# The ragged last memory tile as stacked products in the middle batches, and a reordered tail, in a cross-attention kernel

**Profile.** The page is one execution under the profiler, slowest core; times in us unless marked ns, Lnnn a source line. Parts: engine busy times, 40 slices in busy tenths (PEclk is TensorE's granted clock), DMA queues, the critical chain, the costliest instruction groups (busy, mean ns, idle before and its releaser), DMA issues.

```text
span 544.8 us, 8828 instructions
## 1 busy us (share of the span) xinstructions
PE 536.1 (98%) x2432; PEld 438.8 (81%) x2432; DVE 479.8 (88%) x758; ACT 316.3 (58%) x601; POOL 148.5 (27%) x127
## 2 busy tenths in 40 slices
PE   8999999999999999999999999999999999999994
PEld 7877888888888888888888888888888888888883
DVE  3789959999799997899888997999979999789966
ACT  4676636565474755566365664666546575557523
POOL 0005600154002630046200650015400263004704
PEclk9999999999999999999999999999999999999999
DMA  9964372620575108831277114762068510301033
GB/s 227 270 130 78 93 119 67 108 72 27 137 163 113 59 0 170 176 87 39 79 132 160 62 39 111 158 106 84 12 144 165 113 49 15 120 26 40 1 117 116
DMA packets 184337, 54.25 MB, mean 100 GB/s; under 512 B 161528, under 2 KB 174848, under 8 KB 184320
## 3 DMA queue, kind: packets, MB, share of 16 engines
q1 hardware_dynamic: 183792, 53.52, 42.8%
q10 hardware_dynamic: 528, 0.52, 0.3%
HBM read 45.63 MB, written 8.39 MB: 99 GB/s over the span
## 4 chain that ended last, share of the span: by engine, by line
PE 96%; DMA 1%; DVE 1%; ACT 0%; SPq 0%; issue 0%; POOL 0%; POOLq 0%; ACTq 0%; DVEq 0%
PE bank L364 22%; PE bank L366 22%; PE bank L365 22%; PE bank L548 9%; PE bank L549 9%; PE bank L550 9%; PE bank L569 1%; PE bank L466 1%; DMA mem_raw<-in_ctx_dram 1%; PE bank L583 1%; PE bank L451 1%; PE bank L439 1%; DVE fused L1031 0%; DVE fused L1023 0%; SPq L312 0%; ACT squares_out L738 0%
## 5 line engine op out<-in xcount | busy, mean ns | idle before, releaser
L1185 POOL TENSOR_TENSOR psum_rows<-psum_rows,p_tmp 128x512 f32<-128x512 f32 (+1 forms) x88 | 123.0, 1398 | 71.6 <-ACT p_tmp L711 70.0
L875 DVE TENSOR_TENSOR p_lo<-p_tmp,p_hi 128x512 fp32r<-128x512 f32 (+1 forms) x104 | 92.6, 891 | 5.5 <-ACT p_hi L673 5.4
L1185 POOL TENSOR_TENSOR psum_rows<-p_tmp 128x512 f32<-128x512 f32 x8 | 10.4, 1300 | 276.2 <-ACT p_tmp L711 276.2
L711 ACT ACTIVATE p_tmp<-s 128x512 f32<-128x512 f32 (+1 forms) x104 | 64.5, 626 | 30.5 <-DVE s L916 29.3
L364 PE MATMUL bank<-q_hi,mt_hi 128*128 128x512 f32 (+1 forms) x208 | 81.8, 393 | 0.0
L365 PE MATMUL bank<-q_lo,mt_hi 128*128 128x512 f32 (+1 forms) x208 | 81.2, 390 | 0.0
L366 PE MATMUL bank<-q_hi,mt_lo 128*128 128x512 f32 (+1 forms) x208 | 81.2, 390 | 0.0
L548 PE MATMUL bank<-p_hi,mem_hi 128*128 128x512 f32 (+1 forms) x208 | 81.1, 390 | 0.0
L549 PE MATMUL bank<-p_lo,mem_hi 128*128 128x512 f32 (+1 forms) x208 | 81.0, 390 | 0.0
L550 PE MATMUL bank<-p_hi,mem_lo 128*128 128x512 f32 (+1 forms) x208 | 81.0, 389 | 0.0
L673 ACT ACTIVATE s<-bank 128x512 f32<-128x512 f32 (+1 forms) x104 | 62.0, 596 | 19.3 <-PE bank L366 18.9
(11 more groups left out here) (94 smaller groups left out, 1023.7 us busy)
## 6 DMA issues: line engine op xcount, KB each, us to landing
mem_raw<-in_ctx_dram SPq DMA_DIRECT2D x48, 256.0 KB, 3.0
mem_blocks<-in_ctx_dram SPq DMA_DIRECT2D x64, 136.0 KB
x_again<-in_x_dram SPq DMA_DIRECT2D x32, 256.0 KB, 2.7
out_dram<-fused SPq DMA_DIRECT2D x32, 256.0 KB, 2.1
x_raw<-in_x_dram SPq DMA_DIRECT2D x112, 64.0 KB, 2.0
mem_blocks<-in_ctx_dram SPq DMA_DIRECT2D x56, 64.0 KB, 2.0
x_raw<-in_x_dram SPq DMA_DIRECT2D x4, 256.0 KB, 4.9
gate<-in_L_xattn_W_gate_dram SPq DMA_DIRECT2D x2, 512.0 KB, 6.2
```

The costliest lines, as they stand in the source:

```text
L711: nc.scalar.activation(p_tmp[0:r, t % TMP_RING, :], s[0:r, t, :], ACT.Exp, scale=float(D) ** -0.5).then_inc(exp_done, 1)
L875: return nc.vector.tensor_tensor(dst, src, hi.bitcast(F32), ALU.subtract)
L1185: nc.gpsimd.tensor_tensor(psum_rows[0:r, :], a, p_tmp[0:r, t % TMP_RING, :], ALU.add).then_inc(p_added, 1)
```

**Old kernel.**

| what | value |
|---|---|
| time, median of 3 | 546.85 us (546.77 to 548.07) |
| the profiled execution's own time | 546.85 us |
| its span in the profile | 544.8 us |
| PE busy | 536.1 us, 98% of the span |
| DVE busy | 479.8 us, 88% |
| ACT busy | 316.3 us, 58% |
| POOL busy | 148.5 us, 27% |
| granted TensorE clock | 0.998 |
| PE's share of the chain of waits that ended last | 96% |
| waits of PE on another engine, in the list of waits | one of 1.5 us, at the start |

**Reference program.**

```python
memory_proj = einsum('bme,de->bmd', memory, W_mem)          # 8 x 1601 x 512
scores = einsum('bnd,bmd->bnm', x, memory_proj) / sqrt(512)
attn = softmax(scores, axis=-1)
memory_context = einsum('bnm,bmd->bnd', attn, memory_proj)
gate_input = concatenate([x, memory_context], axis=-1)
gate = sigmoid(einsum('bnf,df->bnd', gate_input, W_gate) + b_gate)
fused = x + gate * memory_context
out = fused * rsqrt(mean(square(fused), -1) + 1e-6) * norm_w
```

**Patch.** In batches 1 to 6 (not in the first and the last) the last memory tile takes four matmuls, two for each half of u, in place of six. The 65-row tile leaves 63 rows of the contraction unused; they are filled with 63 rows of the hi*lo term, and the two rows that are left over go behind the lo*hi term. For this the last tile's memory rows are loaded twice, and SP issues four copies within SBUF in each batch: two rows of mem_hi behind mem_lo, 63 rows of p_lo behind p_hi, 65 rows of p_hi and two rows of p_lo into a new tile `lo_terms`. Three of these wait for the last p_lo, and PE waits for all four.

In the tail the first context's first half is begun before the second halves of the first two gate products, and the output of block 1 on DVE is moved from behind the last block's `scale_by_norm` to ahead of the last block's `gate_ctx`.

```diff
+    BEHIND = P - LAST
+    REST = LAST - BEHIND
+        lo_terms = sb("lo_terms", [P, N], F32R)
+        stacked = sem("stacked")
...
                     sp.dma_start(mem_raw[0:LAST, slot, :], mem[b, (MT - 1) * P : M, :]).then_inc(in_mem[p], 16)
+                    sp.dma_start(mem_raw[LAST:P, slot, :], mem[b, (MT - 1) * P : (MT - 1) * P + BEHIND, :]
+                                 ).then_inc(in_mem[p], 16)
+
+            def stack_last_tile(b):
+                def copy(dst, src):
+                    sp.dma_start(dst.bitcast(F32), src.bitcast(F32)).then_inc(stacked, 16)
+                t, behind = MT - 1, slice(LAST, LAST + REST)
+                sp.wait_ge(mem_has_lo, MP * (b + 1))
+                copy(mem_lo[behind, t, :], mem_hi[BEHIND:LAST, t, :])
+                sp.wait_ge(p_has_lo, MT * (b + 1))
+                copy(p_hi[LAST:P, t, :], p_lo[0:BEHIND, t % LO_RING, :])
+                copy(lo_terms[0:LAST, :], p_hi[0:LAST, t, :])
+                copy(lo_terms[behind, :], p_lo[BEHIND:LAST, t % LO_RING, :])
...
                 if not last:
                     for p in range(RAW_PAIRS):
                         load_mem_again(b + 1, p)
+                    stack_last_tile(b)
                 for j in range(NT):
                     store(b - 1, j)
...
+            def weighted_last_tile(b):
+                t, k = MT - 1, LAST + REST
+                pe.wait_ge(stacked, 64 * b)
+                for c in range(CT):
+                    cs = slice(c * P, (c + 1) * P)
+                    dst = bank[U_BANK + c][:, :]
+                    nc.tensor.matmul(dst, mem_hi[:, t, cs], p_hi[:, t, :], start=False, stop=False)
+                    last = nc.tensor.matmul(dst, mem_lo[0:k, t, cs], lo_terms[0:k, :], start=False, stop=True)
+                    if c == 0:
+                        last.then_inc(pe_u_first, 1)
+                last.then_inc(pe_u, 1)
...
-                    weighted(b, t)
+                    if first or t < MT - 1:
+                        weighted(b, t)
+                    else:
+                        weighted_last_tile(b)
...
-            for c in range(CT):
-                for j in (0, 1):
-                    tail_gate(j, c)
-            context(B - 1, 0, True)
+            for j in (0, 1):
+                tail_gate(j, 0)
+            context(B - 1, 0, True, [0])
+            for j in (0, 1):
+                tail_gate(j, 1)
+            context(B - 1, 0, True, [1])
...
-                act.wait_ge(in_mem[p], 16 * (b + 1))
+                act.wait_ge(in_mem[p], (16 if p < MP - 1 else 32) * (b + 1))
                 ts, raw, r = mem_pair(p)
+                r = P
                 copy(mem_hi[0:r, ts, :], mem_raw[0:r, raw, :]).then_inc(mem_has_hi, 1)
...
             gate_input(B - 1, 3, True)
+            dve.wait_ge(root_done, B + 1)
+            output(B - 1, 1)
             gate_ctx(B - 1, 3, True)
             add_x(B - 1, 3)
             scale_by_norm(3)
-            dve.wait_ge(root_done, B + 1)
-            output(B - 1, 1)
```

More of the change, by code:

```diff
@@ L503, in tail_gate, with context @@
                     last.then_inc(pe_g, 1)
-            def context(b, j, tail=False):
+            def context(b, j, tail=False, halves=range(CT)):
                 if j >= 2 and not tail:
@@ L510, in context @@
                 n = slice(j * P, (j + 1) * P)
-                product(ctx_bank(j, tail)[:, :], [
-                    (u_hi[:, c, n], u_lo[:, c, n], wt_hi[:, c, :], wt_lo[:, c, :]) for c in range(CT)
-                ]).then_inc(pe_ctx, 1)
+                last = product(ctx_bank(j, tail)[:, :], [
+                    (u_hi[:, c, n], u_lo[:, c, n], wt_hi[:, c, :], wt_lo[:, c, :]) for c in halves
+                ], start=(halves[0] == 0), stop=(halves[-1] == CT - 1))
+                if halves[-1] == CT - 1:
+                    last.then_inc(pe_ctx, 1)
             def gate_x(b, j, first):
```

**Outcome.** The edit hardly moved the run time (-0.38%).

| | before | after |
|---|---|---|
| median of 7 runs each | 547.69 us (546.77 to 548.14) | 545.89 us (545.26 to 546.08) |
| profiled execution, its own time | 546.85 us | 546.02 us |
| its span | 544.8 us | 544.0 us |
| busy PE / DVE / ACT / POOL | 536.1 / 479.8 / 316.3 / 148.5 us | 533.3 / 480.4 / 315.9 / 148.0 us |

The ratio of after to before is 0.9962, with a 95% interval of 0.9952 to 0.9971: the kernel became 0.38% faster, about 2.1 us of 547.7. The two medians differ by 1.80 us, which lies in that interval too.

What follows compares the result with a forecast made beforehand. PE alone was taken to set the pace in the middle batches. From 546.85 us, less 2.8 (matmuls), less 0.3 (filled hole), plus 0.1 (output), less 0.2 (store), came 543.65 us, predicted as 543.7, range 542.7 to 545.0 us.

Steps and rivals of the forecast that it cites:

- starting point: Time of the whole kernel before the change, from which the forecast subtracted its gains: 546.85 us.
- PE sets the pace, and fewer matmuls shorten the batch: Middle batches: PE, busy 98% of the span, loses two matmuls in each of six batches, 12 x 0.232 = 2.8 us.
- The wait for the copies: Before PE's ragged tile: copies land in 3 to 4 us of 5.97 us, leaving about 2 us of slack.
- The first context's half as filler: Tail: three context matmuls fill PE's hole before the second half's u_lo, gaining about 0.3 us, nearly all passed on by DVE.
- The moved output: Tail on DVE: block 1's output, about 0.74 us, goes into a 0.70 us gap before the last gate step, costing 0.1 us.
- the earlier store: End of the tail: storing block 1's output earlier leaves the last store less company, worth 0.2 us.

**Why the prediction was wrong.**

The main cause of the measured gain is the stacking. With the ragged tile's six matmuls cut to four, six batches take 384.68 us instead of 387.24, with or without the tail changes, and the kernel with the stacking alone has the same ratio to before, 0.9961, as the whole change, 0.9962. The prediction had the direction and this cause right. Its gain of 3.2 us was too large, its starting point too low, and its range of 542.7 to 545.0 us missed the measured 545.89.

- **PE sets the pace, and fewer matmuls shorten the batch: right.** The prediction took 0.232 us for each of twelve matmuls, 2.8 us. Measured were 2.56 us, 0.43 us a batch instead of 0.46. The tile itself saves the 0.46 (0.93 us instead of 1.39). The prediction held that full tiles go at the pace of the ragged one; they start 0.227 us apart, not 0.232. Where the other 0.04 us a batch go is not settled: the first seven scores matmuls behind the stacked tile take 1.63 us and took 1.61 before.
- **The wait for the copies: right that it costs nothing.** The prediction gave them 3 to 4 us of the 6 us between the last p_lo and the tile. SP had issued the last of them 2.35 us after the last p_lo, 3.6 us ahead of PE, and PE waited in none of the six batches. When they landed was not seen, so the 3 to 4 us themselves are neither confirmed nor refuted.
- **The first context's half as filler: right.** The prediction said 0.3 us. The two kernels that differ in this alone, both with the stacking and with the output at its old place, are 0.33 us apart from the first row sums to the end. The hole in PE is gone, and DVE passes the gain on.
- **The moved output: the step that failed.** The prediction counted 0.1 us of cost for an output of about 0.74 us laid into a gap of 0.70 us on DVE, and 0.2 us of gain from the earlier store: 0.1 us of gain in all. It cost 0.5 us: putting it back alone shortened the span from the first row sums to the end from 445.4 to 444.8 us, and the measured median from 545.89 to 544.89. The output was priced by its length where it stood, and who would be busy beside it at the new place was not counted. There POOL multiplies block 2 by the norm weights for 1.27 us, from 537.33 us on in the trace of the kernel before, and the output took 1.75 us. So the last block's gate step began 1.0 us late. With POOL's product cut to 4 of 512 columns, and nothing else changed, the output took 0.75 us and the gate step followed its tanh within 0.06 us. At its old place the output had held up only POOL's small sum for the last root, 0.60 us instead of 0.19, so 0.4 of the 1.0 us came back at the end. The earlier store gave about 0.1 us: from the start of the last DVE instruction to the end of the span it is 3.02 us after, 3.10 with the output put back.
- **What a neighbour on POOL does to DVE.** The output reads `fused` and `norm_rows`, both in SBUF, and goes from 0.75 to 1.75 us beside POOL's product. The trace of the kernel before had the warning in it. The subtraction that makes p_lo, two SBUF inputs, took from 0.65 to 1.78 us, while the shift of the scores, which reads one operand from PSUM, took 0.65 to 0.68 us all 104 times, beside the same POOL sums too. Two timelines of the kernel before:

```profile
504.47 0.68 DVE L916 TENSOR_TENSOR s<-s,bank 128x512 f32<-128x512 f32 x1
505.07 1.37 DVE L875 TENSOR_TENSOR p_lo<-p_tmp,p_hi 128x512 fp32r<-128x512 f32 x1
```

```profile
502.88 4.71 POOL L1185 TENSOR_TENSOR psum_rows<-psum_rows,p_tmp 128x512 f32<-128x512 f32 x3
```

  The Trainium skill, "SBUF — State Buffer", section "Who interferes with whom", says that a DVE instruction with two SBUF inputs contends with a GpSimd instruction that reads SBUF, and that one with at most one SBUF input, outside the two-port modes, does not. The traces agree: from 0.75 to 1.75 us for the output, and never over 0.68 us for the shift of the scores.
- **The starting point: wrong by luck of the sample.** The prediction subtracted from 546.85 us, the median of three runs, two of which were below 546.9 us. Of the 29 later runs of this kernel only three were. The median of 22 of them, measured beside the experiments, was 548.16 us, from 546.84 to 548.70. Two more profiles of the unchanged kernel, at 548.79 and 548.54 us, differ from the first at the start only: PE waits 1.7 and 1.4 us at about 25 us for the gate weights, and 0.3 and 0.2 us at about 6 us for a block of x. Everything behind the first row sums takes 447.7 us in all three. The kernel after had the wait for the gate weights in its profile as well, 1.4 us, and so had four other variants, one of them without the stacking. So the wait belongs to no change here; it varies from run to run, and the first profile of before was the only one of eight without it. Why the load lands sooner in some runs stays open.

Put together: behind the first row sums, where the start plays no part, the change gains 447.71 - 445.35 = 2.36 us, which is 2.56 for the stacking, 0.33 for the filler, less 0.53 for the output. The interval of the measured ratio means 1.6 to 2.6 us.

The forecast of 543.65 us was 2.24 us below the measured 545.89. Of this the starting point is 0.84 us, the moved output 0.63 (0.53 of cost in place of 0.1 of gain), and the stacking 0.24, less 0.03 for the filler. The 0.56 us that are left are the difference between the gain of 2.36 us and the 1.80 us by which the medians of seven runs differ; the start, which varies by more than that, is enough to explain it, but this was not shown.

**What to carry to other kernels.**

When an instruction is moved into a gap of its own engine, price it by what runs on the other engines at the new place, not by its length at the old one. Here a DVE instruction with two SBUF operands took 1.75 us beside a POOL product and 0.75 without it. And before a forecast of half a per cent is made in absolute time, look at how far the runs of the kernel before lie apart: a wait in the first 25 us can move the base by more than half of the expected gain.

**What the runs showed of the hardware that was not expected.**

- A DVE scalar_tensor_tensor over 128x512 float32 with both tensors in SBUF took 0.75 us without a large POOL instruction beside it and 1.75 us beside a 1.27 us POOL tensor_tensor, in two kernels alike, with and without added DMA traffic. It works the other way too: POOL's 128x1 sum took 0.60 us beside such a DVE instruction and 0.19 us without one.
- Issuing one copy within SBUF kept SP for 0.80, 0.78 and 0.64 us (63, 65 and 2 partitions of 2 KB); with four copies in a batch, PE waited for none of them.
- The same load of the gate weights landed 8.2 us after its issue in one profile of the unchanged kernel and 9.9 us in another, with its issue at 15.9 and 16.1 us.
